# Five units of two experts ahead of the routing plan, and products of constants on TensorE between the two stages

**Trace summary.** The page is one execution under the profiler, slowest core; times in us unless marked ns, Lnnn a source line. Parts: engine busy times, 40 slices in busy tenths (PEclk is TensorE's granted clock), DMA queues, the critical chain, the costliest instruction groups (busy, mean ns, idle before and its releaser), DMA issues.

```text
span 502.5 us, 10877 instructions
## 1 busy us (share of the span) xinstructions
PE 432.2 (86%) x3442; PEld 401.2 (80%) x3442; DVE 297.6 (59%) x941; ACT 243.8 (49%) x576; POOL 228.5 (45%) x301
## 2 busy tenths in 40 slices
PE   2999999999999980186799689999989999899990
PEld 1788888887878870175799689999989899899990
DVE  2345677676676767426457266575565585584550
ACT  3656765665666644044336254464454463363440
POOL 3232333575765755675143253434444442535442
PEclk9999999999999995579799889999999999999996
DMA  8796655698788763355665635645638344434342
GB/s 268 232 324 220 218 186 169 225 323 295 235 265 260 220 203 94 120 152 172 187 166 109 183 54 121 177 80 149 132 62 226 74 65 110 64 69 69 62 61 24
DMA packets 41020, 80.73 MB, mean 161 GB/s; under 512 B 6000, under 2 KB 26352, under 8 KB 40816
## 3 DMA queue, kind: packets, MB, share of 16 engines
q1 hardware_dynamic: 29120, 64.31, 40.1%
q0 software_dynamic: 11712, 15.67, 17.7%
q10 hardware_dynamic: 144, 0.21, 0.1%
HBM read 60.58 MB, written 25.44 MB: 171 GB/s over the span
## 4 chain that ended last, share of the span: by engine, by line
PE 60%; DVE 13%; DMA 11%; issue 6%; ACT 3%; POOL 2%; SPq 1%; POOLq 1%; DVEq 0%; ACTq 0%
PE bank L1073 57%; DMA out<-yo,sidx_now 3%; DMA out<-base 3%; DMA hg<-payload 2%; PE bank L1195 2%; POOL payload L466 2%; DVE avT L764 1%; ACT base L601 1%; DMA x_sb<-x 1%; DMA payload<-pad 1%; DMA out<-yo_fb,sidx_fb 1%; PE bank L1088 1%; DVE x L744 1%; DVE stat L748 1%; ACT avT L582 1%
## 5 line engine op out<-in xcount | busy, mean ns | idle before, releaser
L507 POOL DMA_INDIRECT out<-yo,sidx_now x54 | 85.2, 1579 | 59.5 <-DVE yo L968 48.5
L1073 PE MATMUL bank<-hgT,wg_sb 128*128 128x256 f32 x648 | 95.8, 285 | 7.3 <-DVE hgT L956 7.2
L1073 PE MATMUL bank<-hgT,wu_sb 128*128 128x256 f32 x648 | 94.6, 283 | 0.0
L1073 PEld LDWEIGHTS bank<-hgT,wg_sb 128*128 128x128 f32 x648 | 85.3, 193 | 8.7 <-DVE hgT L956 6.9
L1073 PE MATMUL bank<-wd_sb,act 128*128 128x256 f32 x648 | 89.3, 287 | 1.3 <-DVE act L991 1.2
L1073 PEld LDWEIGHTS bank<-hgT,wu_sb 128*128 128x128 f32 x648 | 84.6, 192 | 0.0
L1073 PEld LDWEIGHTS bank<-wd_sb,act 128*128 128x128 f32 x648 | 81.6, 193 | 2.1 <-DVE act L991 2.1
L678 ACT ACTIVATE gel<-bank 128x256 f32<-128x256 f32 x108 | 41.3, 383 | 85.6 <-PE bank L1073 83.6
L987 DVE TENSOR_TENSOR bank<-gel,bank 128x256 f32<-128x256 f32 x108 | 46.1, 427 | 51.1 <-ACT gel L678 47.5
L466 POOL DMA_INDIRECT payload<-hrow,slot_i x64 | 61.2, 956 | 32.2 <-issue 18.2
L674 ACT ACTIVATE act<-bank 128x256 fp32r<-128x256 f32 x108 | 41.2, 382 | 36.5 <-DVE bank L987 35.5
(11 more groups left out here) (181 smaller groups left out, 687.4 us busy)
## 6 DMA issues: line engine op xcount, KB each, us to landing
cx_sb<-cx SPq DMA_DIRECT2D x31, 872.0 KB, 5.0
hg<-payload SPq DMA_DIRECT2D x31, 272.0 KB, 3.0
payload<-pad SPq DMA_DIRECT2D x9, 544.0 KB, 4.4
x_sb<-x SPq DMA_DIRECT2D x32, 112.0 KB, 5.0
out<-base SPq DMA_DIRECT2D x32, 112.0 KB
raw_g<-wg SPq DMA_DIRECT2D x5, 512.0 KB, 5.4
raw_u<-wu SPq DMA_DIRECT2D x5, 512.0 KB, 6.6
raw_d<-wd SPq DMA_DIRECT2D x5, 512.0 KB, 6.9
```

The lines of the kernel that those rows point to most:

```text
L507: gp.indirect_dma_start(out=out, out_offset=bass.IndirectOffsetOnAxis(ap=idx[:, i:i + 1], axis=0), in_=src[:, i, :], in_offset=None, compu ...
L1073: return t_e.matmul(o, l, r, start=first, stop=last)
```

**Old kernel.**

| | us |
|---|---|
| median of 3 runs (lowest to highest) | 506.79 (504.23 to 507.16) |
| profiled execution, its own time | 504.25 |
| span of the profiled execution | 502.5 |
| TensorE matmul busy, share of the span | 432.2, 86% |
| VectorE busy | 297.6, 59% |
| ScalarE busy | 243.8, 49% |
| GpSimd busy | 228.5, 45% |

**Reference program.**

```python
x = x + tanh(g_xattn) * xattn(layernorm(x), ctx, ctx, ...)   # sigmoid attention, 375 context rows per batch
h = layernorm(x).reshape(3584, 256)
w_topk, e_topk = top_k(softmax(h @ Wr), 2)
pos = rank of each (row, expert) within its expert, in row order
keep = pos < 1024
buf[e, pos] = h                                              # [8, 1024, 256]
r = rms(buf, norm_w)
buf_out = (gelu(r @ Wg) * (r @ Wu)) @ Wd + buf               # 256 -> 512 -> 256 per expert
combined = h + sum over the kept experts of w_topk * buf_out[e, pos]
fout = (gelu(rms(h, f_norm) @ fWg) * (rms(h, f_norm) @ fWu)) @ fWd + h     # 256 -> 128 -> 256
x = x + tanh(g_ffn) * where(any expert of the row overflowed, fout, combined)
```

**Change tried.** Two units of expert 0 and three of expert 2 are now early. The first four need rows of the first three groups alone, the fifth those of the first four. The order of the experts is now 2, 0, 1, 3 to 7, after two units of expert 0. The results of the first four early units go to buffers of their own (`yo_early`). Each unit's weights and row numbers (64 B per row) come by a second DMA into an eight-slot ring, where GpSimd copied them out of `hg`. Parts C and D of the last group are placed inside the first unit, the plan after the second. Expert 1's place in the weight order is taken by expert 2, whose weights are loaded at batch 15 and split at batches 20 and 26 and in the first unit. Expert weights from the fourth on are loaded by ScalarE's queue, no longer by SyncE's. After a single fallback's gate and up products, the next unit is turned before the last `down` of the expert. TensorE multiplies constants four times after the last attention output, and twice after the first turn.

```diff
+ORDER = (0, 2, 1, 3, 4, 5, 6, 7)
+SEQ = (ORDER[1], ORDER[0]) + ORDER[2:]
-EARLY = 2
-GAP = EARLY * UNIT
+FIRST, SECOND = 2, 3
+EARLY = FIRST + SECOND
+GAP = SECOND * UNIT
+RING = 8
-            8: (("E", 3), ("E", 4)), 14: (("E", 5),)}
+            8: (("E", 3), ("E", 4)), 14: (("E", 5),), 20: (("E", 6), ("E", 7)), 26: (("E", 8), ("E", 9))}
...
+        yo_early = cx_sb[:, 2:4, :].rearrange("p s c -> p (s c)")[:, 0:(EARLY - 1) * 2 * H].rearrange("p (u c d) -> p u c d", u=EARLY - 1, c=2)
 # SyncE
-                if b == 17:
+                if b == 15:
                     sp.wait_ge(s["w_split"], 6)
-                    load_expert(1)
+                    load_expert(sp, 1)
...
             def load_unit(g, row):
...
-                sp.dma_start(hg[:], payload[bass.ds(row, UNIT), :].rearrange("(p c) d -> p c d", c=2)).then_inc(s["hg_in"], 16)
+                sp.dma_start(hg[:], rows).then_inc(s["hg_in"], 16)
+                    sp.dma_start(at, rows[:, :, H:PAY]).then_inc(s["hg_in"], 16)
...
-            for i in range(HR):
-                sp.wait_ge(sc_out[i], 16 * 2 * len(range(i, GROUPS[INNER][0], HR)))
-            for g in range(EARLY):
-                load_unit(g, g * UNIT)
+            rows_landed(LATE)
+            load_unit(0, PITCH * ORDER[0])
+            for t in ROWS_AT[B - 1]:
                 store_base(t)
+            load_unit(1, PITCH * ORDER[0] + UNIT)
+            for t in range(LATE, GROUPS[INNER][0]):
+                store_base(t)
+            load_unit(2, PITCH * ORDER[1])
...
+            load_unit(3, PITCH * ORDER[1] + UNIT)
+            rows_landed(GROUPS[INNER][0])
...
+            load_unit(4, PITCH * ORDER[1] + 2 * UNIT)
             sp.wait_ge(s["plan_ok"], 1)
...
-                    if k + 3 < E:
-                        sp.wait_ge(s["w_split"], 6 * (k + 2))
-                        load_expert(k + 3)
+                    load_unit(first, PITCH * SEQ[k] + done * UNIT)
+                    prepare(k - 1)
 # GpSimd
             for t in range(LATE, B):
                 scatter_rows(t)
-                if t in EXTRAS_AT:
-                    extras(EXTRAS_AT[t])
...
-            pool.sem_inc(s["yo_free"], 1)
+            pool.sem_inc(s["yo_free"], EARLY)
+            for u in range(EARLY - 1):
+                scatter(u, u, yo_early[:, u], sidx_now, yo_ok, added)
+                landed(u, added, None)
             pool.wait_ge(s["plan_ok"], 1)
...
                         scatter(g, u, yo, sidx_now, yo_ok, added)
-                        extras(pool.snap(g + 2))
                         landed(u, added, "yo_free")
 # ScalarE
-            for t in range(LATE, GROUPS[INNER][0]):
-                make_base(t)
             exponential(INNER)
...
-            unit(0, 0, bases=tuple(range(GROUPS[INNER][0], B)))
-            unit(1, 0, 1)
+            unit(0, 0, bases=tuple(range(LATE, GROUPS[INNER][0])), splits=(4, 5))
+            unit(1, 0, bases=tuple(range(GROUPS[INNER][0], 28)))
+            unit(2, 0, bases=tuple(range(28, B)))
+            for u in range(3, EARLY):
+                unit(u, 0)
...
+                    if k + 3 < E:
+                        act_e.wait_ge(s["w_split"], 6 * (k + 2))
+                        load_expert(act_e, k + 3)
 # VectorE
-            for part in ("A", "N", "B", "C", "D"):
-                parts[part](INNER)
...
+            part_A(INNER)
+            next_hT(1)
+            part_N(INNER)
+            part_B(INNER)
+            unit(0, 0, None, between={0: (part_C,), 2: (part_D,)}, splits=(4, 5))
+            unit(1, 0, ORDER[0])
...
             dve.sem_inc(s["plan_ok"], 1)
-            unit(1, 0, 0, 1)
+            unit(2, 0, ORDER[0])
+            for u in range(3, EARLY):
+                unit(u, 0, ORDER[1])
...
                 elif k + 1 < len(FBLOCKS):
+                    next_hT(dve.snap(lo + k + 2))
                     product_fallback(k + 1)
...
-                    next_hT(dve.snap(lo + k + 2))
 # TensorE
             output(31)
-            ranks1(INNER)
-            ranks2(INNER)
-            mm(r_tot, ones[0:S, :], pre2[:, GROUPS[INNER][1], 0:E + 1].bitcast(F32), True, True).then_inc(s["tot_ps"], 1)
...
+            def idle_products(n):
+                for _ in range(n):
+                    mm(ps_r[:, 0:2 * H], ones[:], zeros[:], True, True)
+
+            idle_products(4)
             next_hT(0)
+            idle_products(2)
             pe.wait_ge(s["w_split"], 6)
-            unit(0, 0, 0, None)
+            ranks1(INNER)
+            unit(0, 0, 0, None, ranks_at=2)
             unit(1, 0, 0, 0)
+            pe.wait_ge(s["w_split"], 12)
+            unit(2, 0, 1, 0)
+            for u in range(3, EARLY):
+                unit(u, 0, 1, 1)
             pe.wait_ge(s["plan_ok"], 1)
...
                     gate_up_fallback()
-                    down(lo, FBLOCKS[k] % 2, 3)
                     next_hT(pe.snap(lo + k + 1))
+                    down(lo, (FBLOCKS[k] + 1) % 2, 3)
```

More of the change, by code:

```diff
@@ L65, in raw_of, with q_of @@
     return 0 if e == 0 else (e + 1) % 2
+def q_of(e):
+    return e if e < 2 else (e + 1) % 2
 def raw_count(e):
@@ L252, in build @@
                  "tot_ps plan_ok fill_out raw_fb f_hi f_split w_hi w_split "
-                 "hg_in gT_ps gT_hi gT_ok exr_ok yo_free fyo_free dn_ps fb_ps fgel_ok fprod_ok fhi_ok fact_ok fdn_ps settled").split()
+                 "hg_in gT_ps gT_hi gT_ok unit_out yo_free fyo_free dn_ps fb_ps fgel_ok fprod_ok fhi_ok fact_ok fdn_ps settled").split()
         s = {n: sem(n) for n in names}
@@ L281, in single_before, with load_expert @@
             return FBLOCKS.index(e - 1) if e - 1 in FBLOCKS[:-1] else None
+        def load_expert(engine, e):
+            q = raw_of(e)
+            x_e = ORDER[e]
+            engine.dma_start(raw_g[q], wg[x_e].rearrange("(k p) f -> p k f", p=128)).then_inc(raw_in[q], 16)
+            engine.dma_start(raw_u[q], wu[x_e].rearrange("(k p) f -> p k f", p=128)).then_inc(raw_in[q], 16)
+            engine.dma_start(raw_d[q], wd[x_e].rearrange("(k p) d -> p k d", p=128)).then_inc(raw_in[q], 16)
+            with nc.allow_non_contiguous_dma(reason="8 B of a norm's weights per row"):
+                engine.dma_start(raw_n[q][:], norms[:, x_e, :]).then_inc(raw_in[q], 16)
         block = stack.enter_context(nc.Block())
@@ L303, in _ @@
                 load_cx(t // 2)
-            sp.dma_start(payload[0:GAP, :], pad[0:GAP]).then_inc(s["pad_in"], 16)
+            for e, units in ((ORDER[0], FIRST), (ORDER[1], SECOND)):
+                sp.dma_start(payload[PITCH * e:PITCH * e + units * UNIT, :], pad[0:units * UNIT]).then_inc(s["pad_in"], 16)
             sp.wait_ge(s["c_gp"], 1)
             sp.dma_start(out[N:N + UNIT, :].rearrange("(p c) d -> p (c d)", c=2), zeros[:]).then_inc(s["fill_out"], 16)
[L308 to L314, removed]
             def load_fallback():
@@ L355, in _, with load_unit @@
-            for i in range(HR):
-                sp.wait_ge(sc_out[i], 16 * 2 * len(range(i, GROUPS[INNER][0], HR)))
-            for g in range(EARLY):
-                load_unit(g, g * UNIT)
-            for t in range(GROUPS[INNER][0], B):
-                store_base(t)
+            def load_unit(g, row):
+                if isinstance(g, int):
+                    if g:
+                        sp.wait_ge(s["gT_ps"], g + 1)
+                    slot = g % RING
+                else:
+                    sp.wait_ge(s["gT_ps"], sp.snap(g + 1))
+                    sp.wait_ge(s["unit_out"], sp.snap(g + 1))
+                    settle(sp, s["settled"])
+                    slot = sp.snap(g & (RING - 1))
+                rows = payload[bass.ds(row, UNIT), :].rearrange("(p c) d -> p c d", c=2)
+                sp.dma_start(hg[:], rows).then_inc(s["hg_in"], 16)
+                at = ring[:, slot] if isinstance(slot, int) else ring[:, bass.ds(slot, 1)].rearrange("p o c w -> p (o c) w")
+                with nc.allow_non_contiguous_dma(reason="64 B of weights and row number per row"):
+                    sp.dma_start(at, rows[:, :, H:PAY]).then_inc(s["hg_in"], 16)
@@ new lines, in rows_landed @@
+            def rows_landed(before_row):
+                for i in range(HR):
+                    sp.wait_ge(sc_out[i], 16 * 2 * len(range(i, before_row, HR)))
+            rows_landed(LATE)
+            load_unit(0, PITCH * ORDER[0])
+            for t in ROWS_AT[B - 1]:
+                store_base(t)
+            load_unit(1, PITCH * ORDER[0] + UNIT)
+            for t in range(LATE, GROUPS[INNER][0]):
+                store_base(t)
+            load_unit(2, PITCH * ORDER[1])
+            for t in range(GROUPS[INNER][0], 28):
+                store_base(t)
@@ L361, in _ @@
+            load_unit(3, PITCH * ORDER[1] + UNIT)
+            rows_landed(GROUPS[INNER][0])
+            for t in range(28, B):
+                store_base(t)
+            load_unit(4, PITCH * ORDER[1] + 2 * UNIT)
             sp.wait_ge(s["plan_ok"], 1)
@@ L374, in cumulated, with prepare @@
```

(101 more changed lines are left out.)

134 lines of the change are left out of this document (64 added, 70 removed).

**Forecast.** TensorE was taken to bound the expert stage, with the change acting where it stands idle; gains of about 31 us less 16 us given back made a net 15 us, forecast 488 us, range 478 to 499.

**Outcome.** Slower: a run takes 2.5% more time than it did.

The changed kernel takes 519.68 us (median of 4 runs, 517.98 to 521.03) where the kernel before takes 506.90 (median of 4 runs): ratio 1.0248, 95% interval 1.0208 to 1.0287. It is slower, and the forecast was 488 us.

A forecast was written before the change was run, and what follows sets the result against it.

The forecast's parts named there:

- the backlog: GpSimd's output adds of five early units end near 277; TensorE stands about 9 us and loses 2 us of clock.
- a cycle of 7.5 us per unit: GpSimd's scatter of one unit's result, taken from the kernel before (258.61 to 266.10) for five adds in a row.
- The sum: Whole kernel: gains of about 31 us less 16 us given back, a net gain of 15 us.
- Turning before the last down some 1.5 us at each of two single fallbacks: Expert stage: the next unit's turn ahead of the expert's last down gains some 1.5 us at each fallback.
- Extra splits in attention, 1 us: Attention stage: additional splits of expert weights cost 1 us.
- part D of the last group's routing: Inside the first unit: row scatters start after it, so GpSimd reaches the first unit's scatter at 239 instead of 233.08.
- ScalarE's queue frees SyncE of its wait for split weights, so most of the 4.23 us go: Expert weight loads: moving them off SyncE removes most of the 4.23 us TensorE stood for a unit's load before 282.92.
- The early units: Start of the expert stage: first unit starts 11 to 13 us earlier; three further early units remove the 5.87 us stand.
- The 5 us of clock regained: TensorE runs at half clock after a stand; with stands removed, regained clock is worth some 5 us.
- The way to the slower side that was named: Expert 2's shifted rows need a fifth unit (8.7 us) and GpSimd's backlog costs 25 us; time near 510 us.

**Why the prediction was wrong.**

**The main cause of the slowdown is GpSimd's output adds.** Five early units finish before GpSimd can add any of them to the output. It adds them one after another from 242.5 to 287 us, each time waiting for both adds to land, while later units share one result buffer, `yo`. VectorE stands 13.83 us for that buffer and TensorE 11.94 us behind it, then runs at half clock for five us. With the adds of the first four units left out the kernel took 506.07 us instead of 519.68: 13.6 us, as much as the whole loss against the 506.90 us of before.

**The prediction had this mechanism, and a little too small, so most of the miss lies elsewhere.** It priced the backlog at 11 us (9 us of stand, 2 us of clock), with a cycle of 7.5 us per unit; it cost 13.6. In a row of five the cycles were 6.8 to 10.5 us (copies at 242.51, 252.28, 259.04, 269.54, 279.87, 287.58), because the adds took 2.3 to 6.1 us to land; the three landings above five us within this row follow padding issued at 243.15 and 261.77 and 1.5 MB of weights issued at 268.77, and behind the shortest nothing of that size was issued. The Trainium skill ("DMA: Bandwidth & Descriptors", Anatomy of one DMA) says that the fixed cost of a DMA that GpSimd issues, some 2 us, is mostly the wait for the write's receipt. The trace agrees only as to the shortest landing, 2.32 us; most are longer. But a net gain of 15 us was forecast, and the profiled execution lost 13.4 of its span: of these 28 us the backlog's size explains under 3.

**The step that failed most: nothing was put down for the units behind the first single fallback.** The sum has no cost there, only a gain of 1.5 us at the second fallback. From the first unit behind the first fallback to the end the changed kernel lost 14.2 us (at equal work 0.8 ahead of the kernel before there, 13.4 behind at the end), half of the miss. Nor do the early adds explain it: with those of the first four units left out the kernel was 14.9 us ahead at that mark and 0.9 behind at the end. By the turns of TensorE 6.3 us go to one unit that takes 15.16 us instead of 8.86, because VectorE waits for `yo` again (TensorE stands 4.55 us), 4.2 to the second fallback and the unit behind it, and 2.9 to two units from 402 to 424 us. Ahead of that second stand for `yo` two adds took 6.74 us to land, issued 1 to 3 us after ScalarE's queue had begun to issue 1.5 MB of weights. In the changed kernel and the five variants that load weights on that queue the adds behind this load took 5.2 to 8.2 us. With the weights back on SyncE the slow landing moved along with them (7.05 us, behind weights issued from 389.79 on) and the stand for `yo` as well (3.74 us at 407.29). So weights in transfer beside the adds are the likely cause of this stand; no run took that traffic away, so it is not shown.

**"Turning before the last down some 1.5 us at each of two single fallbacks" had the wrong sign.** A fallback is short, so the next unit's load isn't there when its turn comes, and TensorE, with the down behind the turn, stands for 2.25 and 3.49 us and runs at half clock behind it. With the old order alone put back the ratio to the kernel before fell from 1.0248 to 1.0107, some 7 us; 5.2 us of it stand in the profile, some 3.8 of them at the two fallbacks by the count of matmuls, and as the stands there are no shorter in sum, that part is the clock's.

**"Extra splits in attention, 1 us" missed what the load does.** Attention ended 5.9 us later, and mostly not by splits: the weights of the second expert, now loaded at batch 15, stand ahead of the context loads and base stores that the next batches need. From the output of batch 15 to the end of attention the changed kernel took 4.7 us longer than before; with that load alone put back to batch 17, and the extra splits kept, 0.4 us longer, and the kernel took 515.98 us, 3.7 us less.

**The start of the backlog isn't set by one wait.** The prediction blamed part D of the last group's routing, placed inside the first unit. With parts C and D put back ahead of the unit, the last row scatters began 6.3 us earlier and the adds only 2.4 us, as GpSimd also waits for the last base stores; the stand was 11.50 us and the time 514.87 us, not clearly apart from the changed kernel.

**"ScalarE's queue frees SyncE of its wait for split weights, so most of the 4.23 us go" was true of that stand and worth nothing.** The transfer then runs beside the unit load at the second fallback (issued at 367.3, turned at 374.2). With the weights put back on SyncE alone the kernel took 520.90 us: of two late stands one went and one shrank to 0.86 us, and three others, of 5.89, 4.84 and 3.74 us, came. The Trainium skill ("Trainium Kernel Development and Optimization", Key Constraints) says that DMAs issued from different engines run on the same 16 DMA engines, and that a second issuer saves only issue time. The two times are in line with it: 520.90 against 519.68 us. Nor was it the second, small load of each unit: without it the kernel took 520.45 us.

**What held.** The early units were worth about what was forecast: the first unit's products start 8.7 us earlier although attention ends 5.9 us later, the waits of 5.87 and 4.23 us went, and at the fifth unit's turn the lead was 11.1 us, 17 us measured from the end of attention. The 5 us of clock regained did not come: the mean granted clock went from 0.947 to 0.944. The products of constants show no gain: TensorE stood 6.67 us behind them for VectorE's counts, and the first unit ran at a clock of 0.50 as before (0.51). The way to the slower side that was named, a fifth unit of the second expert and a backlog of 25 us, near 510 us, isn't what happened: both kernels load 31 units. And the sum of 15 us gives 489 us from the 504.25 of the profiled execution, not quite the 488 forecast.

**What stays open.** The adds left out, the load at batch 17 and the old order at the fallbacks returned 13.6, 3.7 and some 7 us one by one; they weren't run together, and whether they add up is not shown. Result buffers for all units weren't tried. Why the adds land later than before in the whole second half is narrowed only so far: from the end of the second add to the next copy it is 4.00 us on average against 3.28, from 310 us on, and leaving the small loads out gave 3.84.

**What to carry to other kernels.**

Before work is moved ahead, follow its results to the last engine: a unit that is computed early helps only if whoever writes it out can take it then, and if not, the buffers in between say how soon everything stops. An engine that shows 43% busy can be the limit for 45 us if each of its steps waits for a transfer to land. And a bulk load that moves in time moves its collision: look what must be transferred in the microseconds behind its new place.

**What the runs showed of the hardware.**

- Two indirect adds of 128 rows each land 2.3 to 6.1 us after the second was issued, in one row of five, so that cycles of one chain ran from 6.8 to 10.5 us.
- Behind stands of 2.25 and 0.70 us at a fallback TensorE ran at half clock (six matmuls in 1.65 us); with the down put first, behind stands of 1.58 and 1.41 us, it ran at full clock (0.96 us). That isn't a rule of the order: with the turn first and the early adds left out it ran at full clock behind 2.39 and 0.70 us (0.96 us) and at half clock behind 2.15 and 0.71 us (1.65 us).
- A store issued on SyncE behind 1.5 MB of weights and the next context load (872 KB) landed 8.23 us after its issue, where 3.1 us is the median of such stores in this run.
